# A recommender's attention over a history, one core: the order of VectorE's work in the steady loop and at the change of group, and the place of the exponential on ScalarE

## The chip, the cores and the metric

The kernel runs on one core of one Trainium2 chip. The metric is the device time of one launch in microseconds (us). The kernel before took 1552.6 us, the median of three runs (1548.59 to 1557.15).

The engines are called by their short names below: PE is TensorE, DVE is VectorE, ACT is ScalarE, POOL is GpSimd, SP is SyncE. Each engine runs its own list of instructions in the order in which the kernel writes it; semaphores (s_keys, s_sum and so on) order the engines against each other, and every wait is written by hand.

## The reference, cut to what matters

There are B = 2048 users with a history of up to T = 200 entries each, and embeddings of E = 64 numbers. Each of the three tables has 12500 rows.

```python
user_emb = user_table[user_id]
q = tag_table[target_tag]
target_artist_emb = artist_table[target_artist]
keys = tag_table[hist_tags] + artist_table[hist_artists]          # B, T, E
qx = jnp.broadcast_to(q[:, None, :], keys.shape)
att_in = jnp.concatenate([qx, keys, qx - keys, qx * keys], axis=-1)
h = prelu(einsum('bti,oi->bto', att_in, att_w0) + att_b0, att_a0)   # 80
h = prelu(einsum('bti,oi->bto', h, att_w1) + att_b1, att_a1)        # 40
score = (einsum('bti,oi->bto', h, att_w2) + att_b2)[..., 0]
mask = jnp.arange(T)[None, :] < seq_lengths[:, None]
att = jax.nn.softmax(jnp.where(mask, score, -1000000000.0), axis=1)
hist_att = einsum('bt,bte->be', att, keys)                          # the weighted sum
feat = concatenate([user_emb, q, target_artist_emb, hist_att], axis=1)
z = prelu(feat @ mlp_w0.T + mlp_b0, mlp_a0)
z = prelu(z @ mlp_w1.T + mlp_b1, mlp_a1)
return sigmoid((z @ mlp_w2.T + mlp_b2)[:, 0])
```

Most ids of a history lie outside the tables, and JAX clips an index to the table: they all read the last row. The kernel therefore treats the real ids one by one and the rest of a history as one entry that counts as often as it occurs.

## The kernel before, in words

**Tiling.** The kernel sorts the users by how many slots they need and cuts them into 16 groups of 128, one user per partition. A group is worked off in passes of eight slots per user; groups have 15, 12, 11, 11, 10, 9, 9, 8, 7, 6, 6, 5, 4, 3, 2 and 2 passes after one another, 120 in all. A pass has two halves k = 0 and 1 of four slots each, and there is one set of tiles for each half.

**One pass.** SP copies the row numbers of a half into a small tile (stage). POOL gathers four rows of the bank (the tables in DRAM) into got, one indirect DMA for each slot; got has one buffer for each half, so POOL waits for DVE's fill of the half before (s_summed, counted up by L1182) until it may write the next rows. ACT lifts the rows into the key tile (lift, L648 and L649). DVE's fill adds up pairs (L1182) and multiplies by the query (L1188). PE transposes the keys (L802); ACT copies them out (turn, L638), and also into held (hold, L633), from which the weighted sum is taken. PE runs layer 0 (L808) on top of what ACT has put into its tile from c_q (L624), the share of the query. ACT computes neg (relu0, L661), DVE hid (prelu0, L1200, 81 partitions x 512). PE runs layer 1, ACT relu1 (L665), DVE prelu1 (L1200, 128x256), PE layer 2. When both halves are there, DVE makes the scores and the least of the running softmax (L1216, L1219), ACT the exponential (exp, L669 and L671). DVE then weighs: the times (prob of the ninth slot, L1225), the product of held and prob (part, L1230) and the sum over the slots into held's ninth place (add_up, L1237). held has two sets, by the parity of the pass.

**Lists and setup.** What rows a pass reads is a list of eight for each user. extract (L1156) makes one: the eight greatest of the user's codes (L1164), a cast, their removal (L1170) and a mask (L1173). In the loop DVE makes one list per pass for the next group; the first group makes its own as well. Before a group's first list DVE turns the ids into codes: setup_ids (L1097) and setup_slots (L1126). The first pass of a group may be shorter; its number of slots and the group's last pass are read from small tables into registers (look_ahead on DVE, two loads at L347 and L363; ACT has the same with four).

**A change of group.** The function group writes each engine's list for the last half of the old group, the first pass and the first half of the second pass of the new one, and then the loop over the rest, so that the groups run into one another. DVE has there, besides the pass, look_ahead, the small MLP of the group before the last (mlp_...), finish (the division by the sum of the weights), fresh (a new start of the softmax) and the setup of the next group. SP can load the next group's row of ids only after the setup of the group before (s_setup).

**What sets the order.** It is the order of the calls in group, on each engine by itself. In the loop DVE runs:

```python
fill_next(0, g, i); prelu0(1, i - 1); extract(g + 1, i - first, 1)
prelu1(1, i - 1); fill_next(1, g, i); prelu0(0, i)
scores(i - 1, ...); weigh(i - 1, ...); prelu1(0, i); add_up(i - 1)
```

and ACT runs lift, relu0, step, relu1 for each half, where the step of the second half is base, hold, exp, turn. ACT's hold of pass i waits for the sum of pass i - 1 (s_sum), since the sum reads what hold writes.

## Time and profile before

| | |
|---|---|
| median of three runs | 1552.6 us |
| profiled execution, its own time | 1550.34 us |
| its span | 1548.5 us |
| mean granted clock of PE | 0.607 of full speed |
| busy PE | 1124.1 us, 73% |
| busy DVE | 1091.9 us, 71% |
| busy POOL | 918.4 us, 59% |
| busy ACT | 770.3 us, 50% |

The span goes from the first to the last instruction of the profiled execution. Matmuls overlap and their ends are modelled, so a busy PE is not PE at its peak. POOL's time between two gathers does not count as busy. The first part of the span (up to about 120 us) is the setup, in which the users are sorted and the bank is written; the 16 groups follow. In the rows below a number in square brackets is the idle time of the engine just before the instruction, and the name behind the arrow what ended it; "issue" means that nothing in the profile ended it. A row with x2 holds two instructions.

### The profile page before, as it was taken

The numbers are of one execution on the slowest core, as the hardware profiler recorded it, in microseconds if no ns is written. First come the engines' busy times: TensorE is split into PE (matmuls) and PEld (weight loads), VectorE is DVE, ScalarE is ACT, GpSimd is POOL, SyncE is SP. The second block draws the span as 40 slices with busy tenths as digits, with TensorE's granted clock in tenths as the row PEclk, the third lists the DMA queues.
The fourth block names the chain that finished last, engine by engine and source line by source line (L and its number), as shares of the span: only waits on it lengthen the run. The fifth ranks groups of instructions, "written<-read, shape, count | busy, mean of one in ns | idle before, by whom it ended". The sixth has DMA issues, their size and how long they took to land. (4 is left out here: it accounts for less than half of the span.)

```text
span 1548.5 us, 22824 instructions
## 1 busy us (share of the span) xinstructions
PE 1124.1 (73%) x3593; PEld 569.1 (37%) x3594; DVE 1091.9 (71%) x3135; ACT 770.3 (50%) x2086; POOL 918.4 (59%) x967
## 2 busy tenths in 40 slices
PE   0014888869969878868877969879686969677655
PEld 0002343334434434434444434434343434334332
DVE  3816778677777777768767777677777777767765
ACT  2402555545545555554555545545454545455442
POOL 7733776657757746756766647657474647455510
PEclk9999555555565565565555565555556565666675
DMA  7881111411211111111111101112021102011110
GB/s 274 220 308 20 26 25 24 32 18 27 29 25 25 28 24 22 25 29 22 26 30 22 33 15 26 30 19 34 15 35 18 31 15 36 15 28 30 27 16 3
DMA packets 83747, 66.16 MB, mean 43 GB/s; under 512 B 60118, under 2 KB 66902, under 8 KB 82966
## 3 DMA queue, kind: packets, MB, share of 16 engines
q0 software_dynamic: 31232, 35.52, 13.0%
q1 hardware_dynamic: 51730, 24.05, 6.1%
q10 hardware_dynamic: 772, 6.47, 1.0%
q14 instruction: 11, 0.09, 0.0%
q8 instruction: 2, 0.03, 0.0%
HBM read 53.82 MB, written 18.04 MB: 46 GB/s over the span
## 5 line engine op out<-in xcount | busy, mean ns | idle before, releaser
L561 POOL DMA_INDIRECT got<-bank,stage x832 | 796.3, 957 | 518.4 <-issue 248.1
L808 PE MATMUL p<-keys_t,w_keys 128*81 128x512 f32 x480 | 454.8, 1049 | 44.8 <-ACT keys_t L638 44.5
L802 PE MATMUL p_t<-ident,keys 128*128 128x128 f32 x960 | 250.4, 412 | 157.7 <-DVE keys L1188 157.7
L825 PEld LDWEIGHTS p_s<-w,hid 128*128 128x128 f32 x960 | 224.5, 299 | 285.0 <-issue 285.0
L815 PE MATMUL p_1s<-hid,w 81*64 81x256 f32 x960 | 255.3, 622 | 6.3 <-DVE hid L1200 6.3
L661 ACT ACTIVATE neg<-p 81x512 f32<-81x512 f32 x240 | 141.6, 590 | 218.4 <-PE p L808 217.8
L802 PEld LDWEIGHTS p_t<-ident,keys 128*128 128x128 f32 x960 | 179.3, 223 | 170.1 <-DVE keys L1188 169.9
L1200 DVE SCALAR_TENSOR_TENSOR hid<-neg,coslopes,p 81x512 f32<-81x512 f32 x240 | 177.4, 739 | 59.1 <-ACT neg L661 58.6
L825 PE MATMUL p_s<-w,hid 128*128 128x2 f32 x960 | 194.2, 307 | 26.1 <-DVE hid L1200 25.0
L638 ACT ACTIVATE keys_t<-p_t 128x512 f32<-128x512 f32 x240 | 141.0, 588 | 90.1 <-PE p_t L802 90.1
L1200 DVE SCALAR_TENSOR_TENSOR hid<-neg,coslopes,p_1s 128x256 f32<-128x256 f32 x240 | 114.3, 476 | 95.0 <-ACT neg L665 95.0
L808 PEld LDWEIGHTS p<-keys_t,w_keys 128*81 128x81 f32 x480 | 80.3, 226 | 216.9 <-issue 216.9
L633 ACT ACTIVATE held<-keys 128x256 f32 x240 | 98.9, 412 | 116.5 <-DVE keys L1188 110.8
L1182 DVE SCALAR_TENSOR_TENSOR keys<-got,pair 128x64 f32<-128x64 f32 x416 | 98.6, 278 | 70.0 <-ACT keys L649 69.5
L1237 DVE TENSOR_REDUCE held<-part 128x585 f32 x120 | 142.1, 1184 | 0.0
L624 ACT ACTIVATE p<-c_q 81x512 f32 (+1 forms) x240 | 141.2, 588 | 0.0
L1188 DVE TENSOR_TENSOR keys<-keys,query 128x256 f32<-128x256 f32 x240 | 102.3, 426 | 32.9 <-DVE keys L1182 2.8
L665 ACT ACTIVATE neg<-p_1s 128x256 f32<-128x256 f32 x240 | 91.6, 382 | 60.3 <-PE p_1s L815 60.2
L1230 DVE TENSOR_TENSOR part<-held,prob 128x585 f32<-128x585 f32 x120 | 92.5, 771 | 37.5 <-DVE prob L1225 37.5
L648 ACT ACTIVATE pair<-slot_pair 128x2 f32 x240 | 48.1, 200 | 127.2 <-issue 78.0
L815 PEld LDWEIGHTS p_1s<-hid,w 81*64 81x64 f32 x960 | 70.4, 195 | 79.1 <-issue 44.8
L1164 DVE MAX8 top<-codes 128x8 f32<-128x400 f32 x137 | 77.9, 568 | 1.1 <-issue 0.4
(169 smaller groups left out, 850.7 us busy)
## 6 DMA issues: line engine op xcount, KB each, us to landing
got<-bank,stage POOLq DMA_INDIRECT x832, 2.4
bank<-main SPq DMA_DIRECT2D x2, 3104.0 KB
group_row<-sorted_rows SPq DMA_DIRECT2D x17, 204.0 KB
stage<-slot_rows SPq DMA_DIRECT2D x208, 2.0 KB
row_sb<-hist SPq DMA_DIRECT2D x4, 800.0 KB, 27.7
bank<-tag_table SPq DMA_DIRECT2D x1, 3125.0 KB
bank<-artist_table SPq DMA_DIRECT2D x1, 3125.0 KB
main<-tag_table ACTq DMA_DIRECT2D x1, 3104.0 KB
```

Of the source, the lines that this page charges most:

```text
L561: pool.indirect_dma_start(out=tile[k][:, t, :], out_offset=None, in_=bank, in_offset=bass.IndirectOffsetOnAxis(ap=by[k][:, t:t + 1].bitcas ...
L624: act.activation(p_0[k][0:X0, :].rearrange("x (t b) -> x t b", b=P), c_q[:, bass.ds(g % 2, 1), :].broadcast_to([X0, CHUNK, P]), ACT.Copy)
L633: act.activation(held[:, bass.ds((i % 2) * (PASS + 1) + k * CHUNK, CHUNK), 0:E], keys[k][:, :, E:P], ACT.Copy) \
L638: act.activation(keys_t[k][:, :], p_t[k][:, :], ACT.Copy).then_inc(s_keys_t[k], 1)
L661: act.activation(neg_0[k][:, :], p_0[k][0:X0, :], ACT.Relu, scale=-1.0).then_inc(s_neg0[k], 1)
L802: mm = pe.transpose(p_t[k][:, t * P:(t + 1) * P], keys[k][:, t, :], ident[:, :])
L808: pe.matmul(p_0[k][0:X0, :], w_keys[:, :], keys_t[k][:, :], start=False, stop=True, skip_group_check=True).then_inc(s_l0[k], 1)
L815: mm = pe.matmul(p_1[k][s * HALF_P:(s + 1) * HALF_P, :], w_1[:, :], by_parity[:, s], start=True, stop=True)
L825: mm = pe.matmul(p_s[:, c:c + 2], hid_1[k][:, t * P // 2:(t + 2) * P // 2], w_2[:, :], start=True, stop=True)
L1188: dve.tensor_tensor(keys[k][:, :, 0:E], keys[k][:, :, E:P], asked.broadcast_to([P, CHUNK, E]), ALU.mult) \
L1200: dve.scalar_tensor_tensor(hid, neg, coslope, x, ALU.mult, ALU.add).then_inc(done, 1)
L1237: dve.tensor_reduce(so_far, part[:, :, :].rearrange("p t e -> p e t"), AX_X, ALU.add).then_inc(s_sum, 1)
```

## The change

The weighted sum is put off. In the loop, product and sum of pass i - 2 stand where pass i's first half begins: the product behind fill_next(0, i), the sum behind prelu0(1, i - 1). They stood behind the scores of pass i - 1 before. At a change of group the same holds: the sum of the old group's last pass but one stands behind the first fill of the new group, that of its last pass behind the first fill of the second pass. ACT's hold of pass i now waits for the product of pass i - 2 (s_part, begun one ahead), and no longer for a sum. The times are taken out of weigh and run once for each group, for its first pass; the other passes multiplied by one there.

extract has two halves, extract_top and extract_rows; in the loop the first stands behind fill_next(1, i), the second behind the scores. setup_ids has five parts (signs, some, ids, stamps, codes), which with setup_slots make six; signs, some and ids now stand in the first pass of a group, stamps and codes in the second. DVE's look_ahead stands behind prelu1(1, first - 1). ACT's exp stands behind the copy of the transposed keys of the second half, not between hold and that copy.

The core of the diff (signs, some, ids, stamps and codes hold the instructions of setup_ids unchanged):

```diff
-                    act.wait_ge(s_sum, i)
+                    act.wait_ge(s_part, i)
...
-                step(1, first, g, first - 1 if before else None)
+                step(1, first, g)
+                if before:
+                    exp(first - 1)
...
-                    step(1, i, g, i - 1)
+                    step(1, i, g)
+                    exp(i - 1)
...
-            def weigh(i, g, n):
+            def times(i, g):
+
+                dve.wait_ge(s_planned, 1)
+                dve.wait_ge(s_prob, i + 1)
+                dve.tensor_tensor(prob[:, 0:1], prob[:, 0:1], slot_times[:, bass.ds(g % 2, 1)], ALU.mult) \
+                    .then_inc(s_timed, 1)
+
+            def weigh(i, g):
                 weighed = held[:, bass.ds((i % 2) * (PASS + 1), PASS + 1), :]
...
                 dve.wait_ge(s_sum, i + 1)
-                dve.wait_ge(s_timed, i + 1)
+                dve.wait_ge(s_timed, g + 1)
...
             def add_up(i):
...
-                dve.wait_ge(s_part, i + 1)
+                dve.wait_ge(s_part, i + 2)
...
                 fill_first(0, g, first)
                 if before:
+                    weigh(older_pass, g - 1)
                     prelu0(1, first - 1)
-                look_ahead(g)
+                    add_up(older_pass)
+                setup_signs(g + 1)
                 if before:
                     prelu1(1, first - 1)
+                look_ahead(g)
                 fill_first(1, g, first)
+                setup_some(g + 1)
                 prelu0(0, first)
...
                     scores(first - 1, g - 1, r_ago, n_ago)
+                setup_ids(g + 1)
                 if older:
                     mlp_home(g - 2)
-                if before:
-                    weigh(first - 1, g - 1, n_ago)
-                if older:
                     mlp_prelu1(g - 2)
                 prelu1(0, first)
-                if before:
-                    add_up(first - 1)
 
                 fill_next(0, g, second)
                 if older:
                     mlp_result(g - 2)
+                if before:
+                    weigh(first - 1, g - 1)
                 prelu0(1, first)
                 if before:
+                    add_up(first - 1)
                     finish(g - 1, first)
...
-                setup_ids(g + 1)
+                setup_stamps(g + 1)
                 prelu1(1, first)
                 fill_next(1, g, second)
+                setup_codes(g + 1)
                 prelu0(0, second)
                 scores(first, g, r, 0)
...
-                weigh(first, g, 0)
                 prelu1(0, second)
+                times(first, g)
                 extract(g + 1, 0, 1)
-                add_up(first)
...
                         fill_next(0, g, i)
+                        weigh(i - 2, g)
                         prelu0(1, i - 1)
-                        extract(g + 1, i - first, 1)
+                        add_up(i - 2)
                         prelu1(1, i - 1)
                         fill_next(1, g, i)
+                        extract_top(g + 1, 1)
                         prelu0(0, i)
                         scores(i - 1, g, r, i - 1 - first)
+                        extract_rows(g + 1, i - first, 1)
                         if not before:
                             extract(0, i + SOON, 0)
-                        weigh(i - 1, g, i - 1 - first)
                         prelu1(0, i)
-                        add_up(i - 1)
```

The next two pieces show DVE's order at the head of the loop, before and then after; ISA rows are register and wait instructions without work, hid_01 is the layer-0 result of the second half of the pass before, keys0 the first half of this pass.

```order
L1182 SCALAR_TENSOR_TENSOR keys0<-got0,pair0 128x64 x2
L1188 TENSOR_TENSOR keys0<-keys0,query 128x4x64
L1200 SCALAR_TENSOR_TENSOR hid_01<-neg_01,coslopes,p_01 81x512
L1164 MAX top<-codes 128x8
L1165 ISA
L1169 CAST top_int<-top 128x8
L1170 MATCH_REPLACE codes<-top,codes 128x400
L1173 ISA
L1173 TENSOR_SCALAR slot_rows<-top_int 128x8
L1200 SCALAR_TENSOR_TENSOR hid_11<-neg_11,coslopes,p_1s 128x256
```

After the change, at the same place on DVE:

```order
L1202 SCALAR_TENSOR_TENSOR keys0<-got0,pair0 128x64 x2
L1208 TENSOR_TENSOR keys0<-keys0,query 128x4x64
L1251 REGISTER_ALU
L1254 ISA
L1254 TENSOR_TENSOR part<-held,prob 128x585
L1220 SCALAR_TENSOR_TENSOR hid_01<-neg_01,coslopes,p_01 81x512
L1261 ISA
L1261 TENSOR_REDUCE held<-part 128x65
L1220 SCALAR_TENSOR_TENSOR hid_11<-neg_11,coslopes,p_1s 128x256
```

The list of eight has left the place in front of hid_11, and the product and the sum of an older pass have come there.

The next two pieces show DVE at a change of group, from the old group's last hid_01 to the first pass's second keys, before and after; the two TENSOR_LOAD are look_ahead's register loads.

```order
L1200 SCALAR_TENSOR_TENSOR hid_01<-neg_01,coslopes,p_01 81x512
L347 ISA
L347 TENSOR_LOAD first_pass
L347 ISA x2
L1285 ISA
L363 TENSOR_LOAD rest_even
L363 ISA x2
L1200 SCALAR_TENSOR_TENSOR hid_11<-neg_11,coslopes,p_1s 128x256
L1182 SCALAR_TENSOR_TENSOR keys1<-first_got1,pair1 128x64 x2
L1188 TENSOR_TENSOR keys1<-keys1,query 128x4x64
```

After the change, from the sum behind that hid_01 on:

```order
L1097 TENSOR_SCALAR within<-places,group_row 128x200
L1099 TENSOR_SCALAR minus<-group_row 128x400
L1220 SCALAR_TENSOR_TENSOR hid_11<-neg_11,coslopes,p_1s 128x256
L347 ISA
L347 TENSOR_LOAD first_pass
L347 ISA x2
L1309 ISA
L363 TENSOR_LOAD rest_even
L363 ISA x2
L1202 SCALAR_TENSOR_TENSOR keys1<-first_got1,pair1 128x64 x2
L1208 TENSOR_TENSOR keys1<-keys1,query 128x4x64
L1106 SCALAR_TENSOR_TENSOR some<-within,group_row 128x400
```

The loads have gone from the front of hid_11 to the front of keys1; the signs stand where the loads were, and some follows the keys.

The last two pieces show DVE in the second half of a change, from the end of setup_slots to the first of the next group's lists, before and after.

```order
L1225 TENSOR_TENSOR prob<-prob,slot_times 128x1
L1230 ISA
L1230 TENSOR_TENSOR part<-held,prob 128x585
L1200 SCALAR_TENSOR_TENSOR hid_10<-neg_10,coslopes,p_1s 128x256
L1164 MAX top<-codes 128x8
L1165 ISA
L1169 CAST top_int<-top 128x8
L1170 MATCH_REPLACE codes<-top,codes 128x400
L1173 REGISTER_ALU
L1173 TENSOR_SCALAR slot_rows<-top_int 128x8
L1237 ISA
L1237 TENSOR_REDUCE held<-part 128x65
```

After the change:

```order
L1220 SCALAR_TENSOR_TENSOR hid_10<-neg_10,coslopes,p_1s 128x256
L1245 ISA
L1245 TENSOR_TENSOR prob<-prob,slot_times 128x1
L1176 MAX top<-codes 128x8
L1177 ISA
L1185 CAST top_int<-top 128x8
L1186 MATCH_REPLACE codes<-top,codes 128x400
L1189 REGISTER_ALU
L1189 TENSOR_SCALAR slot_rows<-top_int 128x8
L1176 MAX top<-codes 128x8
```

The product and the sum of the first pass have left this stretch; only the times remain, now behind hid_10.

## Rows read from the trace of the kernel before

**Rows 1.** Busy time by engine (instructions), PEclk, DMA share, GB/s: a steady stretch.

```profile
340.00:420.00 80.00, 74.32 (x224) 37.96 (x224) 59.36 (x159) 46.86 (x128) 60.29 (x64) 0.50 0.15 27
```

**Rows 2.** Timeline of POOL, one steady pass: start us, duration us, instruction, idle before.

```profile
403.92 0.94 POOL L561 DMA_INDIRECT got<-bank,stage  x1 [0.35 <-issue]
405.16 0.94 POOL L561 DMA_INDIRECT got<-bank,stage  x1 [0.30 <-issue]
...
413.99 0.94 POOL L561 DMA_INDIRECT got<-bank,stage  x1 [0.36 <-issue]
```

**Rows 3.** Timeline of DVE, the same steady pass.

```profile
405.57 0.16 DVE L1173 TENSOR_SCALAR slot_rows<-top_int 128x8 int32 x1
...
408.51 0.74 DVE L1200 SCALAR_TENSOR_TENSOR hid<-neg,coslopes,p 81x512 f32<-81x512 f32 x1 [0.69 <-ACT neg L661]
...
410.08 0.16 DVE L1225 TENSOR_TENSOR prob<-prob,slot_times 128x1 f32<-128x1 f32 x1 [0.56 <-ACT prob L669]
```

**Rows 4.** Timeline of ACT, the same pass and a change of group.

```profile
411.17 0.20 ACT L648 ACTIVATE pair<-slot_pair 128x2 f32 x1 [0.24 <-issue]
...
447.69 0.20 ACT L648 ACTIVATE pair<-slot_pair 128x2 f32 x1 [2.65 <-issue]
...
451.40 0.60 ACT L638 ACTIVATE keys_t<-p_t 128x512 f32<-128x512 f32 x1 [1.63 <-PE p_t L802]
```

**Rows 5.** Timeline of POOL, two changes of group.

```profile
449.38 0.94 POOL L561 DMA_INDIRECT got<-bank,stage  x1 [7.99 <-DVE keys L1182]
...
465.61 0.94 POOL L561 DMA_INDIRECT got<-bank,stage  x1 [4.74 <-DVE keys L1182]
...
1010.70 0.94 POOL L561 DMA_INDIRECT got<-bank,stage  x1 [9.65 <-DVE keys L1182]
```

**Rows 6.** Timeline of DVE, second half of the first of these changes.

```profile
448.12 0.48 DVE L1182 SCALAR_TENSOR_TENSOR keys<-got,pair 128x64 f32<-128x64 f32 x2 [2.89 <-ACT keys L649]
...
451.27 0.32 DVE L1102 TENSOR_SCALAR within<-places,group_row 128x200 f32<-128x200 f32 x1
...
452.80 0.35 DVE L1115 TENSOR_TENSOR coded<-some,stamp 128x200 f32<-128x200 f32 x1
...
458.73 0.15 DVE L1225 TENSOR_TENSOR prob<-prob,slot_times 128x1 f32<-128x1 f32 x1
459.12 0.77 DVE L1230 TENSOR_TENSOR part<-held,prob 128x585 f32<-128x585 f32 x1 [0.24 <-DVE prob L1225]
459.80 0.47 DVE L1200 SCALAR_TENSOR_TENSOR hid<-neg,coslopes,p_1s 128x256 f32<-128x256 f32 x1
...
461.56 1.18 DVE L1237 TENSOR_REDUCE held<-part 128x585 f32 x1
462.66 0.57 DVE L1164 MAX8 top<-codes 128x8 f32<-128x400 f32 x1
...
464.35 0.48 DVE L1182 SCALAR_TENSOR_TENSOR keys<-got,pair 128x64 f32<-128x64 f32 x2
```

**Rows 7.** Timeline of DVE: the start, then the first half of both changes.

```profile
114.61 0.33 DVE L1102 TENSOR_SCALAR within<-places,group_row 128x200 f32<-128x200 f32 x1 [2.06 <-issue]
...
437.21 0.48 DVE L1200 SCALAR_TENSOR_TENSOR hid<-neg,coslopes,p_1s 128x256 f32<-128x256 f32 x1 [2.25 <-ACT neg L665]
...
439.33 0.74 DVE L1200 SCALAR_TENSOR_TENSOR hid<-neg,coslopes,p 81x512 f32<-81x512 f32 x1 [0.69 <-ACT neg L661]
...
1001.54 0.74 DVE L1200 SCALAR_TENSOR_TENSOR hid<-neg,coslopes,p 81x512 f32<-81x512 f32 x1 [0.42 <-ACT neg L661]
```

**Rows 8.** Timeline of PE, first half of both changes.

```profile
442.81 1.06 PE L808 MATMUL p<-keys_t,w_keys 128*81 128x512 f32 x2 [0.93 <-ACT keys_t L638]
...
1004.15 1.06 PE L808 MATMUL p<-keys_t,w_keys 128*81 128x512 f32 x2 [0.69 <-ACT keys_t L638]
```

**Rows 9.** Timeline of POOL, one gather of the first and of the fourth group.

```profile
213.26 0.94 POOL L561 DMA_INDIRECT got<-bank,stage  x1 [1.27 <-DVE keys L1182]
...
621.33 1.18 POOL L561 DMA_INDIRECT got<-bank,stage  x1 [0.30 <-DVE keys L1182]
```

More of the change, by code:

```diff
@@ L373, in half @@
             return nc.s_assert_within(col, 0, REGION - PASS // 2,
-                                      skip_runtime_bounds_check_because="a group has at most PASSES passes")
-        def cell(g, n):
-            col = (g % 2) * PASSES + n
-            return nc.s_assert_within(col, 0, 2 * PASSES - 1,
                                       skip_runtime_bounds_check_because="a group has at most PASSES passes")
@@ L671, in exp, with step @@
                 act.activation(score[:, PASS:PASS + 1], least[:, :], ACT.Copy).then_inc(s_carried, 1)
-            def step(k, i, g, scored=None):
+            def step(k, i, g):
                 base(k, i, g)
                 hold(k, i)
-                if scored is not None:
-                    exp(scored)
                 turn(k, i)
@@ L1095, in _, with setup_signs @@
             dve.wait_ge(s_ground, 3)
-            def setup_ids(g):
-                by_table = [x[:, :].rearrange("p (n t) -> p n t", n=2) for x in (group_row, some)]
+            def setup_signs(g):
                 dve.wait_ge(s_planned, 1)
@@ L1154, in setup_slots, with extract_top @@
                                          ALU.is_ge, ALU.mult).then_inc(s_setup, 1)
-            def extract(g, n, into):
+            def extract_top(g, into):
                 left = (codes_0, codes)[into]
@@ L1166, in extract, with extract_rows @@
                 dve.reg_add(made, made, 1)
+            def extract_rows(g, n, into):
+                left = (codes_0, codes)[into]
                 dve.wait_ge(s_planned, 1)
@@ L1174, in extract @@
                                   ALU.bitwise_and).then_inc((s_slots_0, s_slots)[into], 1)
+            def extract(g, n, into):
+                extract_top(g, into)
+                extract_rows(g, n, into)
             def fill(k, tile, done, count, g, i):
@@ L1277, in mlp_place @@
                 dve.tensor_tensor(results[:, :], results[:, :], pm_home, ALU.add).then_inc(s_placed, 1)
[L1279 removed]
+            from_, until, next_until, slots, next_slots, ago, ago_slots, past = (
                 dve.alloc_register(name)
[L1281 removed]
+                for name in ("from_", "until", "next_until", "slots", "next_slots", "ago", "ago_slots", "past"))
             def look_ahead(g):
@@ L1390, in _ @@
             first, _, _ = bounds(dve, from_, until, slots)
-            n_ago, r_ago = last_pass()
+            n_ago, r_ago, older_pass = last_pass()
+            weigh(older_pass, GROUPS - 1)
             prelu0(1, first - 1)
+            add_up(older_pass)
             mlp_prelu0(GROUPS - 2)
@@ L1397, in _ @@
             mlp_home(GROUPS - 2)
-            weigh(first - 1, GROUPS - 1, n_ago)
+            weigh(first - 1, GROUPS - 1)
             mlp_result(GROUPS - 2)
```

31 lines of the change are left out of this document (21 added, 10 removed).

## The prediction

> **What bounds the kernel now.** I read the busy shares of a long steady stretch first, then one steady pass engine by engine, then a change of group, then the start. In the steady stretch TensorE is busy 74.3 of 80 us at a granted clock of 0.50, the lower level (1.2 GHz), so it looks like the limit, with POOL at only 60.3 [rows 1]. But POOL's busy time leaves out the 0.30 us that stands between two gathers. In a steady pass its gathers follow one another without any other wait: 0.94 us each plus 0.30, and the ninth, the first of the next pass, starts 413.99 - 403.92 = 10.07 us after the first [rows 2]. Eight gathers are eight slots, that is one pass. The last of the first four was done at about 408.6 and ACT lifted their rows at 411.17, after 0.24 us of idleness that no engine ended [rows 4]: it waited for the landing. So a steady pass is as long as POOL's eight gathers, and DVE's own idle times in it (0.69 us for ACT's neg, 0.56 for prob, [rows 3]) cost nothing: the sum that stands in front of the next keys (add_up, 1.18 us, [rows 6]) is hidden behind POOL too.
>
> POOL is not the limit where the group changes. There it stands still twice for DVE's fill, before the third pass's gathers (7.99 us in one change of group, 9.65 in another) and, in the first of these changes, 4.74 before the fourth's [rows 5]. I call the passes at a change L (the last of the old group), F, S and T (the first three of the new one). POOL restarts for T 1.26 us after DVE's fill of S began (448.12 to 449.38, [rows 6, 5]), and for the fourth pass 1.26 us after the fill of T began (464.35 to 465.61). Thirteen changes have this second wait (4.4 to 4.75, one 3.8); the first group has something else: seven waits of 1.27 us in its passes, one shown [rows 9], because DVE makes two lists of eight per pass there.
>
> **The second half of a change, fill of S to fill of T.** DVE works without a stop from 448.12 to 464.35, 16.2 us [rows 6], so every instruction moved out of it counts in full. Out go: the signs, the some and the ids of the setup, 451.27 to 452.80, 1.53 us; the first pass's weighted sum, of which 458.73 to 459.80 = 1.07 us held the times (0.15, which stays) and the product, so 0.92; its add_up, 461.56 to 462.66 = 1.10. Sum out: 3.55. In come L's product (459.12 to 459.80 = 0.68) and add_up (1.10), and the reciprocal right behind that add_up has to wait for it, about 0.2 (the wait of part for prob, 0.24, is the nearest row): 2.0. Net 1.5 us earlier, and POOL restarts that much earlier. Next late is DVE itself: after 14.7 us of work POOL would still have waited about 3.2 of its 4.74 us. ACT's hold now waits for L's product, which ends about 450.4; the copy of the transposed keys behind it comes only at 451.40 [rows 4], so nobody is late. Fourteen changes (the two groups of two passes have the same order on DVE): -21 us. Bounds: 1.0 us each if the split parts bring new gaps of the 0.24 kind, 1.7 if the reciprocal's wait is hidden: -14 to -24.
>
> **The first half, last keys of L to fill of S.** Two moves work against each other. L-1's add_up no longer stands in front of F's first fill, which is then held by ACT's lift: some 0.3 us earlier. L-1's product, its sum and the signs move into the 2.25 us in which DVE waited for ACT's neg [rows 7]; 0.7 + 1.1 + 0.5 fits, with TensorE's layer before it 0.2 earlier. But DVE's two register loads (look_ahead) lay in that same wait and now stand behind prelu1 of L, in front of F's second fill, in the open. No row shows them alone. At the start two such loads stand in a gap of 2.06 us [rows 7]; on ACT four stand in 2.65 [rows 4], 1.3 for two. Counted from the start of prelu1, part of which covers them, that is 1.1 to 1.9 us of delay; I take 1.4, nearer ACT's row, since the gap at the start holds waits and register moves besides. With the moved some (0.48) and the 0.2 of lead, DVE's hid of F is 1.0 to 1.3 us later than 439.33.
>
> What hangs on it: the small MLP product on TensorE, layer 1 of F behind it, layer 0 of F's second half (L808), the queries and ACT's lift of S. In the shown change hid starts 10.05 us and L808 6.57 us before POOL's restart at 449.38, and L808 waited 0.93 us for keys_t [rows 7, 8], which stood behind exp (0.4 us, now after it): slack of about 1.2, so the start of S comes about 0.2 us earlier. In the other shown change hid starts only 9.16 us before the restart at 1010.70 and L808 6.55 [rows 7, 8]: there about 0.8 is lost. Eight of the thirteen changes are of the first kind, five of the second: on average 0.2 us, +3 us in all. Bounds: -0.4 each (loads at 1.1, all of the first kind) to +0.9 (loads at 1.9): -6 to +13.
>
 By that, two cost 1.2 (an estimate) and the first half would gain 1 us in all instead of losing 3; DVE's own gap of 2.06 at the start speaks for more, and no run here times one load alone.
>
> **The first group.** DVE's pass has 10.97 us there, POOL waits 1.27 in place of 0.30. After the change the times and prob's wait are gone from the pass and the add_up no longer stands in the circle that returns to TensorE's layer 1. That circle is: hid, scores, least, the list's second half, the second list, prelu1, fill, product, prelu0 on DVE (6.2 us by the rows of a steady pass), then layer 1 and 0 and ACT's neg (3.7): 9.9 us, under POOL's 10.05. Seven waits of 0.97 and two of 0.3 could go, 7.4 us; I take 6, since two lists in a row wait for each other. Bounds -4 to -7.4.
>
> **Steady passes.** Product, sum and list move, none is added; exp goes behind ACT's second copy, which lets TensorE's layer 0 start 0.2 to 0.3 us earlier. POOL's eight gathers are unchanged and the landing still ends the wait, so 0 for some 75 passes. If POOL were not there, the new circle would take about 9.3 us. The tail loses nothing and may gain 1 us, since the product of its first pass no longer stands before two lists: -1 (0 to -1.2).
>
> **Sum.** -21 + 3 - 6 - 1 = -25 us. The profiled execution took 1550.3 us (span 1548.5), so 1525; the median of the runs is 2.3 above it, and I put the change on that: 1528. With all ends together it is -38 to -5, that is 1514 to 1548.
>
> **Rivals.**
> The register loads eat the gain. If every change is of the second kind with loads at 1.9, the first half loses 1.4 and with splits at the bad end the second gains 1.2: 1546 to 1553, no measurable change. For it: the 2.06 row. Against: ACT's 2.65 for four.
>
> The higher clock is lost. L808 at the change took 1.06 us [rows 8], the level of 2.4 GHz; TensorE had worked almost without a gap in the six us up to 440. At the steady level it takes twice that, and with the small products in front of c_q the chain is 1.2 us longer: 14 x 1.2 = +17, 1545. For it: the waits in front of DVE's second fill thin TensorE out just there. Against: its work up to 440 keeps its order and moves by 0.2 us only.
>
> Gathers slow down (the side of slower). A stretch of the fourth group has gathers of 1.05 to 1.25 us, one shown [rows 9], and passes of 10.5 us. If the shifted phase of DVE brings this into the steady passes, each costs 0.5: 75 x 0.5 = +38, 1566. It decides from 50 of 75 passes on. Against: only 36 of 884 gathers took over 1.02 us, and the slow stretch began behind a POOL stall that DVE had no part in.
> The Trainium skill, "SBUF — State Buffer", section "Who interferes with whom", says that DVE in its two-port modes (copy, cast, tensor_scalar) and GpSimd lock each other out of a shared port pair, and a software DMA's descriptors with it; the setup's signs and every list would then slow the gathers they fall on. By that rule this rival is likely; but the gather at 405.16 took 0.94 us with the list's tensor_scalar (405.57) inside it [rows 2, 3], no more than its neighbours.
>
> The pace is not POOL's. If the 10.07 us were DVE's circle after all, passes would fall to 9.3: 75 x 0.75 = -56 more, 1472. Against it: the 0.30 us never grows in a steady pass.
>
> **Chances.** Forecast 0.63 (its own range 1514 to 1543); register loads 0.15; clock 0.10; slow gathers 0.08; pace 0.04. The range of 8 in 10 takes the forecast's, the clock's and most of the loads': 1510 to 1550. This kernel's times tell a change from none at about 0.5% (7.8 us). Faster: forecast and pace, 0.67; same: loads and clock, 0.24 with a little given away; slower: 0.09.
>
> **What would show it.** Right: POOL's wait before the fourth pass at about 3.2 in place of 4.74, its restart 14.7 us after the fill of S began, no 1.27 left in the first group, steady passes still at 10.05. In the first half, hid of F about 1 us later and the distance from L's second fill to POOL's restart unchanged within 0.5. Wrong: steady passes off 10.05 by more than 0.1, a distance in the first half grown by more than 1 us, or L808 at the change at 2.0 us.

## The result: 1.1% faster, by less than forecast, and the profile after

The changed kernel took 1536.67 us (median of seven runs, 1531.41 to 1542.41) against 1550.67 us of the kernel before (seven runs, 1547.18 to 1557.15): ratio 0.9891, 95% interval 0.987 to 0.9911. That is 14.0 us less; the forecast was 25 less, with a range that holds the result.

The profiled execution of the changed kernel was the longest of its seven (1542.41 us, span 1540.5). Its first fill comes at 129.55 us, 6.8 us later than in the profile before (122.75); the work ahead of that is the same, and in the experiments below this start lies between 123 and 131 us. So the profiles are compared from the first fill on: 1424.2 us before, 1409.5 after, 14.7 less, close to the medians. The starts of DVE's 240 fills (two for each pass, read from the timeline) cut this stretch, up to the issue of the output's DMA, into five kinds of pieces that add up to it:

| us, from fill to fill | before | after | measured | forecast |
|---|---|---|---|---|
| first group, up to its last fill | 173.9 | 167.7 | -6.2 | -6 |
| 15 first halves of a change (L's last fill to S's first) | 307.1 | 309.1 | +2.0 | +3 |
| 15 second halves (S's first fill to T's first) | 222.0 | 210.9 | -11.1 | -21 |
| 13 steady stretches (T's first fill to the group's last) | 691.2 | 692.0 | +0.8 | 0 |
| behind the last fill | 29.9 | 29.8 | -0.1 | -1 |
| sum | 1424.2 | 1409.5 | -14.7 | -25 |

(For the two groups of two passes the second half ends with the group's last fill.) Four of the five terms came out within 1.0 us of what was worked; two of them, the first halves and the steady stretches, partly by luck, as the part on the prediction says. The second half was mis-sized by a factor of two.

The change of group of which [rows 5 to 8] show the first, after the change. POOL, timeline:

```profile
213.79 0.94 POOL L556 DMA_INDIRECT got<-bank,stage  x1 [0.31 <-issue]
...
449.35 0.94 POOL L556 DMA_INDIRECT got<-bank,stage  x1 [6.68 <-DVE keys L1202]
...
465.04 1.35 POOL L556 DMA_INDIRECT got<-bank,stage  x1 [3.93 <-DVE keys L1202]
```

The 1.27 us waits of the first group [rows 9] are gone. From restart to restart it is 15.69 us, 16.23 before [rows 5]. The 3.93 us that POOL waits before the second restart were forecast as 3.2 (4.74 before). And the gather behind the second restart takes 1.35 us; in the profile before it takes 0.94 in each of the twelve changes with enough passes to be compared, after the change 1.35 in each.

DVE in that second half, timeline:

```profile
448.10 0.48 DVE L1202 SCALAR_TENSOR_TENSOR keys<-got,pair 128x64 f32<-128x64 f32 x2 [3.97 <-ACT keys L644]
...
449.43 0.29 DVE L1296 TENSOR_SCALAR in_col<-col_ids,home_cur,result 128x16 f32<-128x16 f32 x1
449.80 0.77 DVE L1254 TENSOR_TENSOR part<-held,prob 128x585 f32<-128x585 f32 x1
...
451.14 1.20 DVE L1261 TENSOR_REDUCE held<-part 128x585 f32 x1
452.56 0.16 DVE L1267 RECIPROCAL inv_sum<-held 128x1 f32 x1 [0.22 <-DVE held L1261]
...
461.49 0.15 DVE L1189 TENSOR_SCALAR slot_rows<-top_int 128x8 int32 x1
462.24 0.58 DVE L1176 MAX8 top<-codes 128x8 f32<-128x400 f32 x1 [0.61 <-DVE slot_rows L1189]
...
463.55 0.16 DVE L1189 TENSOR_SCALAR slot_rows<-top_int 128x8 int32 x1
463.78 0.48 DVE L1202 SCALAR_TENSOR_TENSOR keys<-got,pair 128x64 f32<-128x64 f32 x2
464.80 0.77 DVE L1254 TENSOR_TENSOR part<-held,prob 128x585 f32<-128x585 f32 x1
```

DVE no longer works without a stop: it waits 0.22 us for the sum before the reciprocal, as forecast, but also 0.61 us for the first list before it can begin the second. In the later changes this second wait is 0.36 to 0.39. Before the change add_up lay between the two lists and covered it [rows 6]. A later change shows both orders without the longer wait. DVE before the change:

```profile
1182.35 0.48 DVE L1182 SCALAR_TENSOR_TENSOR keys<-got,pair 128x64 f32<-128x64 f32 x2 [2.85 <-ACT keys L649]
...
1183.88 0.73 DVE L1200 SCALAR_TENSOR_TENSOR hid<-neg,coslopes,p 81x512 f32<-81x512 f32 x1
1184.54 0.15 DVE L1243 RECIPROCAL inv_sum<-held 128x1 f32 x1
...
1194.51 0.57 DVE L1164 MAX8 top<-codes 128x8 f32<-128x400 f32 x1
...
1195.88 1.18 DVE L1237 TENSOR_REDUCE held<-part 128x585 f32 x1
1196.97 0.57 DVE L1164 MAX8 top<-codes 128x8 f32<-128x400 f32 x1
...
1198.42 0.48 DVE L1182 SCALAR_TENSOR_TENSOR keys<-got,pair 128x64 f32<-128x64 f32 x2
```

The same stretch after the change:

```profile
1175.43 0.48 DVE L1202 SCALAR_TENSOR_TENSOR keys<-got,pair 128x64 f32<-128x64 f32 x2 [3.93 <-ACT keys L644]
...
1177.82 0.74 DVE L1220 SCALAR_TENSOR_TENSOR hid<-neg,coslopes,p 81x512 f32<-81x512 f32 x1
...
1179.89 0.16 DVE L1267 RECIPROCAL inv_sum<-held 128x1 f32 x1 [0.22 <-DVE held L1261]
...
1187.35 0.57 DVE L1176 MAX8 top<-codes 128x8 f32<-128x400 f32 x1
...
1189.18 0.58 DVE L1176 MAX8 top<-codes 128x8 f32<-128x400 f32 x1 [0.36 <-DVE slot_rows L1189]
...
1190.71 0.48 DVE L1202 SCALAR_TENSOR_TENSOR keys<-got,pair 128x64 f32<-128x64 f32 x2
```

DVE in the first half:

```profile
437.39 0.48 DVE L1220 SCALAR_TENSOR_TENSOR hid<-neg,coslopes,p_1s 128x256 f32<-128x256 f32 x1
439.08 0.48 DVE L1202 SCALAR_TENSOR_TENSOR keys<-first_got,pair 128x64 f32<-128x64 f32 x2 [1.20 <-issue]
...
440.52 0.74 DVE L1220 SCALAR_TENSOR_TENSOR hid<-neg,coslopes,p 81x512 f32<-81x512 f32 x1
```

The two register loads stand in the open: 1.20 us without work that no engine ended, where fill followed prelu1 directly before.

PE in the first half of this change and of a later one:

```profile
442.57 1.06 PE L804 MATMUL p<-keys_t,w_keys 128*81 128x512 f32 x2
...
1374.35 2.00 PE L804 MATMUL p<-keys_t,w_keys 128*81 128x512 f32 x2
```

Layer 0 hardly waits now: 0.16 us at most (0.93 and 0.69 before [rows 8]). But in four of the fifteen changes it runs at the lower clock, 1.86 to 2.00 us for the two instructions; before it was one (1.75). The granted clock is 1.00 of full speed in the first row and 0.50, the lower level, in the second.

ACT, end of the first half:

```profile
444.65 0.36 ACT L680 ACTIVATE c_q<-p_q,b 81x128 f32 x1 [0.28 <-PE p_q L843]
447.66 0.20 ACT L643 ACTIVATE pair<-slot_pair 128x2 f32 x1 [2.65 <-issue]
```

ACT's own four loads still stand between c_q and the lift of S, 2.65 us as in [rows 4].

### The profile page after: what moved, and what is told of

Read it like the earlier page. It is cut to its first block, busy times and chain, and to the rows that moved or that the text cites. A ratio compares the mean times of both kernels' runs of the same rounds, so it can differ in the third digit from the quotient of the medians.

```text
span 1540.5 us, 22689 instructions
## 1 busy us (share of the span) xinstructions
PE 1134.8 (74%) x3593; PEld 571.7 (37%) x3594; DVE 1092.3 (71%) x3032; ACT 772.1 (50%) x2086; POOL 931.3 (60%) x967
## 4 chain that ended last, share of the span: by engine, by line
DMA 26%; issue 17%; DVE 15%; POOL 10%; PE 10%; SPq 4%; DVEq 3%; ACT 3%; ACTq 3%; POOLq 0%
DMA got<-bank,stage 17%; POOL got L556 10%; DMA stage<-slot_rows 8%; PE p_1s L811 3%; DVE keys L1202 3%; PE p L804 2%; PE p_t L798 2%; DVE hid L1220 2%; DVE top L1176 2%; DVE keys L1208 1%; SPq L438 1%; DVE held L1261 1%; DMA first_stage<-slot_rows 1%; DVE part L1254 1%; ACTq L359 1%
## 5 line engine op out<-in xcount | busy, mean ns | idle before, releaser
L798 PEld LDWEIGHTS p_t<-ident,keys 128*128 128x128 f32 x960 | 173.1, 217 | 153.8 <-DVE keys L1208 153.3
```

What stands on the lines that cost most here:

```text
L798: mm = pe.transpose(p_t[k][:, t * P:(t + 1) * P], keys[k][:, t, :], ident[:, :])
```

## The experiments

Each ran beside the kernel before on the same chip; its ratio is to that kernel, and compares with 0.9891 (0.987 to 0.9911) of the changed kernel. The pieces from fill to fill are those of the table.

**loads_gap**, the price of DVE's loads:

```diff
                     prelu1(1, first - 1)
-                look_ahead(g)
                 fill_first(1, g, first)
...
                 prelu1(0, first)
+                look_ahead(g)
                 fill_next(0, g, second)
```

> The changed kernel with one edit: DVE's two register loads stand behind prelu1(0, first), where DVE waits 3.9 us for ACT's lift of the second pass. First theory: in the changed kernel these loads lie in the open between the two fills of a group's first pass (6.19 us on average against 4.54 before) and cost about 1.3 us in each of the fourteen changes. Then this distance falls to about 4.9 us, layer 0 at the change gets the higher clock in all changes (four of fourteen did not have it), and the way from the last fill of the old group to the first fill of the second pass falls from 20.3 us by 1.0 to 1.5: 14 to 20 us less in all, about 1517 to 1523 us. Second theory: that way is set behind layer 0 by the small products and ACT's own four loads (2.6 us), and the loads on DVE lie beside it: less than 0.4 us per change, 1531 to 1537 us.

1528.43 us, ratio 0.9836 (0.981 to 0.9862). The distance between the two fills of F falls from 6.19 to 4.90 us, so two loads cost 1.29 in the open; layer 0 has the higher clock in all changes but the first; the first halves fall by 9.4 us, 0.6 each on average, and some 3 of it is the clock, lower in three changes fewer. That is between the two theories: DVE's share of the way is shorter by 1.3, but half of it or more reappears as a wait behind. The second halves are 2.1 us shorter and the steady stretches 3.3 longer.

```profile
1159.12 0.47 DVE L1202 SCALAR_TENSOR_TENSOR keys<-first_got,pair 128x64 f32<-128x64 f32 x2
...
1168.67 0.48 DVE L1202 SCALAR_TENSOR_TENSOR keys<-got,pair 128x64 f32<-128x64 f32 x2 [3.93 <-ACT keys L644]
```

DVE (timeline of this kernel) still waits 3.93 us for ACT, and the loads fit into that. The Trainium skill, "DMA: Bandwidth & Descriptors", section "Latency and other measured facts", gives about 600 ns as the floor for such a load. This case agrees: 1.29 for two is 0.64 each.

**list_cover**, the wait between the lists:

```diff
-                prelu1(0, second)
-                times(first, g)
                 extract(g + 1, 0, 1)
+                prelu1(0, second)
+                times(first, g)
```

> The changed kernel with one edit: prelu1(0, second) and the times stand between the two lists that DVE makes in a change of group, not before both. First theory: two lists in a row lose 0.4 us, because the second waits 0.36 us for the first one's last instruction, which add_up had covered before the change; the way from the first fill of the second pass to the first fill of the third falls from 15.30 to about 14.9 us, 14 x 0.4 = 5 to 6 us less in all, about 1531 us. Second theory: the wait only moves, because hid of prelu1 now comes 1.8 us later and layer 2 and the next transposes with it: no change of that way and 1536 us.

1529.88 us, ratio 0.9849 (0.9819 to 0.9879). S's first fill to T's first: 15.31 us on average in the changed kernel (the twelve changes behind the first that have a T), 15.03 here, and the list behind prelu1 and the times no longer waits. DVE, timeline:

```profile
1180.56 0.16 DVE L1189 TENSOR_SCALAR slot_rows<-top_int 128x8 int32 x1
1180.63 0.48 DVE L1220 SCALAR_TENSOR_TENSOR hid<-neg,coslopes,p_1s 128x256 f32<-128x256 f32 x1
1181.02 0.15 DVE L1245 TENSOR_TENSOR prob<-prob,slot_times 128x1 f32<-128x1 f32 x1
1181.09 0.57 DVE L1176 MAX8 top<-codes 128x8 f32<-128x400 f32 x1
```

The first theory holds, with 0.28 us in place of 0.4: 3.5 us in all second halves. The wait itself is not fixed: in loads_gap and weigh_pad, whose edits lie elsewhere, it is 0.23 in every change, and the way 0.14 shorter. The first halves are 5.2 us shorter too. Two changes fewer had layer 0 at the lower clock in this execution, which makes some 2 us of it; that any of it comes from the edit is not shown.

**weigh_later** and **weigh_pad**, the slow gather:

```diff
                         fill_next(0, g, i)
-                        weigh(i - 2, g)
                         prelu0(1, i - 1)
+                        weigh(i - 2, g)
                         add_up(i - 2)
```

weigh_pad has `dve.tensor_copy(pad[:, :], zeros[:, 0:W])` in front of weigh as well.

> The changed kernel with one edit: in the loop the product of the weighted sum stands behind prelu0(1, i - 1) and not in front of it, the sum directly behind the product. First theory: the product and hid directly behind a fill make the gather that POOL starts at that moment slow: the first gather behind the fill of the third pass takes 1.35 us in all twelve changes looked at, 0.94 before the change. With hid first it takes about 0.94 to 1.0 again, and since POOL waits for nothing from there to the end of the group, 12 x 0.4 = 5 us are gained: about 1531 us. Second theory: the gather is slow for another reason (the stop before it, its queue): it stays at 1.35, and since ACT's hold waits 0.7 us longer for the product the time is 1536 to 1540 us.

> The kernel with the product behind prelu0 (it took 1555.7 us), with one instruction more on DVE in each pass of the loop: a copy of 65 columns between prelu0 and the product, which moves the product some 0.1 us later. First theory: a gather that has the product begin between 0.65 us before and about 0.4 us after its own start is held until the product is over and ends about 1.57 us after the product's start; otherwise it takes 0.94. In that kernel the product begins 0.36 us after the first gather behind the fill of the third pass, which takes 1.94 us in all changes; with the copy the product begins at about 0.48, the gather takes 0.94 to 1.0 again, and the kernel becomes faster by 12 x 1.0 us in spite of the added work: about 1543 us. Second theory: the gather is slow because DVE is busy for long behind the fill: it stays at 1.94 and the time at 1555 to 1560 us.

1555.74 us, ratio 1.0016 (0.9993 to 1.0038), and 1556.65 us, 1.0023 (1.0005 to 1.0041). Both expectations of a gain were wrong: the gather got slower. The second theory of weigh_later fails with it, for the gather did not stay at 1.35. POOL and DVE of weigh_later behind a T's first fill:

```profile
1205.86 1.94 POOL L556 DMA_INDIRECT got<-bank,stage  x1 [4.17 <-DVE keys L1202]
```

```profile
1206.22 0.76 DVE L1254 TENSOR_TENSOR part<-held,prob 128x585 f32<-128x585 f32 x1
```

The gather takes 1.94 us in all twelve changes, and 2.04 in weigh_pad, where the product begins 0.1 us later. It ends 1207.80, 1.58 us after the product's start; in weigh_pad:

```profile
1208.18 2.04 POOL L557 DMA_INDIRECT got<-bank,stage  x1 [4.04 <-DVE keys L1203]
```

```profile
1208.64 0.76 DVE L1255 TENSOR_TENSOR part<-held,prob 128x585 f32<-128x585 f32 x1
```

again 1.58. In the changed kernel it is 464.80 to 466.39, 1.59. Over the fourteen profiles of this study, every gather that started 0.05 to 0.55 us after a product had begun (420 of 420) ended 1.57 to 1.60 us after the product's start; of 603 that started 0.7 to 1.0 after it, none was slow (slow: over 1.0 us). So the product holds a gather until it is over, and 0.8 us more pass to the gather's end.

The product is not alone in this. The fill's multiplication by the query (0.42 us, also two operands in SBUF) holds a gather too: all 189 that started 0.08 to 0.22 us into it were slow and ended 1.24 to 1.26 us after its start. One in the changed kernel, with no product near, on POOL and on DVE:

```profile
1359.95 1.09 POOL L556 DMA_INDIRECT first_got<-bank,first_stage  x1 [0.30 <-issue]
```

```profile
1359.80 0.42 DVE L1208 TENSOR_TENSOR keys<-keys,query 128x256 f32<-128x256 f32 x1
```

A busy DVE alone does not slow a gather: of 1050 that started while hid of layer 1 (prelu1) ran, one operand of which is in PSUM, none was slow. So weigh_pad came out at the time of its second theory, but not for its reason: the end of the gather moved with the product. Of the 963 gathers that started up to 0.6 us before a product, 151 were slow: 109 began within that multiplication by the query, and the other 42, the 24 behind T's fill among them, are all in weigh_later and weigh_pad, where hid of layer 0 (prelu0; in weigh_pad the copy too) stands directly in front of the product. Why the product holds a gather there that began before it stays open.

The price: the sum of POOL's busy gathers is 870.3 us in weigh_later and 881.8 in weigh_pad against 851.1 in the changed kernel and 843.9 before. Of the 19.2 us of gathers that weigh_later has more than the changed kernel, 17.9 show in its time: the first group takes 5.3 us more, the steady stretches 12.6. In weigh_pad it is 25.7 of 30.7.

**exp_back** and **before_exp**, the place of exp. The first undoes it in the changed kernel, the second does it alone in the kernel before:

```diff
-                step(1, first, g, first - 1 if before else None)
+                step(1, first, g)
+                if before:
+                    exp(first - 1)
...
-                    step(1, i, g, i - 1)
+                    step(1, i, g)
+                    exp(i - 1)
```

> The changed kernel with one edit: ACT's exp stands between hold and the copy of the transposed keys again. First theory: its 0.5 us then delay that copy and layer 0 at each change of group (in the changed kernel layer 0 waits for nothing there; before, it waited 0.7 to 1.1 us for the copy), and the way from the last fill of the old group to the first fill of the second pass grows from 20.3 by about 0.5 us: 14 x 0.5 = 7 us, about 1543 us; steady passes stay at 10.05. Second theory: what follows layer 0 sets the way (small products, ACT's loads), and exp lies beside it: 1535 to 1538 us.

> The kernel before with one edit of the change alone: ACT's exp behind the copy of the transposed keys. First theory: it pays only together with the sum that is put off. The product still stands behind the scores and now waits for prob about 0.6 us longer; in the first group, where DVE sets the pass, this lengthens the passes from 10.9 to about 11.5 (15 x 0.5 = 7 us), the steady passes stay at 10.05, and the changes gain and lose about the same: 1556 to 1562 us. Second theory: layer 0 comes earlier at every change and that alone gives the gain that was lost when exp was put back (about 9 us): 1542 to 1547 us.

exp_back: 1545.97 us, ratio 0.995 (0.9933 to 0.9967), so exp's place is worth about 9 of the 14 us. The first halves grow by 8.4 us; layer 0 waits for the copy again, and it has the lower clock in eight of fifteen changes, four more than in the changed kernel, at 1.1 us each about half of the 8.4. (The profiled execution, 1551.65 us, is 5.7 above the median.) PE, timeline:

```profile
1177.11 1.97 PE L803 MATMUL p<-keys_t,w_keys 128*81 128x512 f32 x2 [0.55 <-ACT keys_t L633]
```

before_exp: 1571.98 us, 1.012 (1.0089 to 1.0151): alone, the same edit makes the kernel slower, by more than either theory said and elsewhere: the first group is unchanged (173.2), the steady stretches grow by 13.2 us and the first halves by 6.2. POOL and DVE of one such pass:

```profile
506.26 1.12 POOL L561 DMA_INDIRECT got<-bank,stage  x1 [0.30 <-issue]
507.69 0.94 POOL L561 DMA_INDIRECT got<-bank,stage  x1 [0.30 <-issue]
509.22 0.95 POOL L561 DMA_INDIRECT got<-bank,stage  x1 [0.59 <-issue]
```

```profile
505.32 0.16 DVE L1226 TENSOR_TENSOR prob<-prob,slot_times 128x1 f32<-128x1 f32 x1 [0.96 <-ACT prob L669]
505.80 0.77 DVE L1231 TENSOR_TENSOR part<-held,prob 128x585 f32<-128x585 f32 x1 [0.32 <-DVE prob L1226]
...
507.98 0.47 DVE L1183 SCALAR_TENSOR_TENSOR keys<-got,pair 128x64 f32<-128x64 f32 x2
```

The product waits 0.96 us for prob (0.56 in [rows 3]), a gather now starts while the product runs and takes 1.12, and the next fill is late for POOL by 0.3 (POOL goes on 1.24 us behind the fill's start, as at its restarts, 1.25 there): passes of 10.47 us. The steady pass before had less to spare than I took.

**setup_whole**, the split of the setup: the five parts stand together behind fresh.

```diff
-                setup_signs(g + 1)
...
-                setup_some(g + 1)
...
-                setup_ids(g + 1)
...
+                setup_signs(g + 1)
+                setup_some(g + 1)
+                setup_ids(g + 1)
                 setup_stamps(g + 1)
+                setup_codes(g + 1)
                 prelu1(1, first)
                 fill_next(1, g, second)
-                setup_codes(g + 1)
```

> The changed kernel with one edit: the five parts of setup_ids stand together again at the old place, behind fresh. First theory: every instruction in the second half of a change counts in full; signs, some and ids come back with 1.6 us, the way from the first fill of the second pass to that of the third grows from 15.3 to about 16.9, the first half gains at most 0.3 us (some no longer stands before hid), and the time grows by 14 x 1.3 to 1.6: 1555 to 1559 us, slower than before the change. Second theory: the gaps that the parts brought take most of it back: 15.3 grows by less than 0.8 and the time is 1541 to 1547 us.

1558.51 us, ratio 1.0041 (1.0023 to 1.0059). S's first fill to T's first grows to 16.7 us, the second halves by 23.1 in all, 1.4 each where there is a T and 2.4 in each of the two groups of two passes: what was moved out counts nearly in full, as the first theory has it. The first halves give 11.7 back (the forecast of 0.3 each was too small; some 3 of it is the clock, lower in the first change alone), and the steady stretches grow by 8.5.

**sum_back**, the weighted sum at its old places:

```diff
                         fill_next(0, g, i)
-                        weigh(i - 2, g)
                         prelu0(1, i - 1)
-                        add_up(i - 2)
...
                             extract(0, i + SOON, 0)
+                        weigh(i - 1, g)
                         prelu1(0, i)
+                        add_up(i - 1)
```

and likewise in the change of group.

> The changed kernel with the weighted sum at its old places again (product and sum of a pass behind its scores, at the changes of group too); times once per group, the setup in parts, the list in halves, the loads and exp stay as changed. First theory: putting the sum off pays in the first group alone (its passes go back to about 10.9 us, +7) and costs elsewhere: the gather behind the fill of the third pass goes from 1.35 back to 0.94 us (-5), and the second half of a change loses the reciprocal's wait and gets the sum between its two lists back (15.3 to about 14.9, -5), so the time stays within 5 us of the changed kernel: 1531 to 1541. Second theory: with the sum between the scores and the next keys DVE is late in the steady passes and in the first half of a change: 10 us or more slower, 1547 to 1555 us.

1561.58 us, ratio 1.005 (1.0027 to 1.0072): the first theory falls. The gather behind T's fill is at 0.94 again, as it said; but the first group costs 11.9 us, not 7, the first halves 3.0, and the second halves 2.5 more and not less. With exp behind the copy, a product that follows the scores has a longer wait for prob (0.96 us in before_exp). So exp's new place needs the sum that is put off: without it the kernel is slower than before, with the rest of the change (here) or alone (before_exp). The other way round the sum put off with exp at its old place (exp_back) is still faster than before.

**act_spread, best1, best2, best3**, from what the rows on ACT point to. act_spread spreads ACT's loads, best1 is loads_gap, list_cover and act_spread together, best2 is act_spread and list_cover with stamps and codes moved, best3 moves ACT's exp at a change once more, behind relu1(0, first):

```diff
+                look_until(g)
                 if before:
                     relu1(1, first - 1)
                 lift_first(1, g, r, first)
+                look_slots(g)
+                look_landed(g, 0)
                 relu0(0, first)
...
                 relu1(0, first)
+                look_landed(g, 1)
                 if older:
                     mlp_exp(g - 2)
                 queries(g + 1)
-                look_ahead(g)
```

```diff
                 prelu1(0, first)
+                setup_stamps(g + 1)
+                setup_codes(g + 1)
 
                 fill_next(0, g, second)
```

> The changed kernel with one edit: ACT's four register loads of a change of group, which stand in one block behind the queries, are spread over places where ACT waits anyway (one before relu1 of the old group's last half, two before relu0(0, first), one before mlp_exp). First theory: the first half of a change is set by ACT: it lifts the second pass's keys only 2.61 us after c_q, and its own loads fill that time. Then the way from the last fill of the old group to the first fill of the second pass falls from 20.3 us by 2.2 to 2.6: 31 to 36 us less in all, about 1502 us; the way to the fill of the third pass stays at 15.3. Second theory: the loads only show up at their new places (relu0 or c_q later) or the lift then waits for something else: 0 to 10 us less, 1527 to 1537 us.

> Three edits of the changed kernel together: DVE's loads behind prelu1(0, first), prelu1(0, second) and the times between the two lists, ACT's loads spread. First theory: the three add up, since they lie on one way one after another: 10 us of the DVE loads, 6 of the lists and 31 to 36 of ACT's: 1484 to 1490 us. Second theory: once ACT's loads are gone the second pass's lift is released by ACT's own queue or the landing, so that DVE's loads bring nothing more: 1495 to 1500 us.

> The changed kernel with ACT's loads spread (1503.2 us so far), prelu1(0, second) between the two lists, and stamps and codes of the setup in front of the second pass's first fill; DVE's loads stay where the change has put them. First theory: in the kernel with ACT's loads spread DVE still waits 1.47 us for that fill, and stamps and codes (0.56 + 0.9 us) fit into this wait, so that the way from the first fill of the second pass to that of the third falls from 15.3 to about 13.6 with the way before it unchanged at 17.3: 14 x 1.7 = 24 us less than 1503, 1479 to 1483 us. Second theory: what leaves the second half comes back as a later first fill: 1495 to 1503 us.

> The kernel best2 with one edit: ACT's exp at a change of group stands behind relu1(0, first), where ACT waits 0.58 us for the last small product, and no longer in front of mlp_x1. First theory: ACT's chain from mlp_x1 over the small product and the queries to the lift of the second pass starts 0.5 us earlier: 14 x 0.3 to 0.5 = 4 to 7 us less than best2. Second theory: that chain is held by layer 0 of the first pass's second half on PE, which comes before the small product: no difference from best2 (within 2 us).

act_spread: 1503.24 us, ratio 0.9682 (0.9654 to 0.971). The lift of S follows c_q at once; ACT, timeline:

```profile
1150.12 0.36 ACT L680 ACTIVATE c_q<-p_q,b 81x128 f32 x1 [0.29 <-PE p_q L848]
1150.62 0.20 ACT L643 ACTIVATE pair<-slot_pair 128x2 f32 x1
```

The first halves fall by 44.4 us (some 3 of it the clock, lower in one change here); 6.9 of it come back in the steady stretches, where more gathers are slow (POOL's busy gathers sum to 860.9 us, 851.1 in the changed kernel). best1: 1501.51 us, 0.9668 (0.9643 to 0.9694), no more than act_spread alone within the intervals: its second theory holds, though the time is 1.5 us above its range. DVE's loads bring nothing once ACT's are gone, since a first half (L's last fill to S's first, the last change left out) takes 17.51 us there and 17.32 in act_spread.

best2: 1474.62 us, 0.9483 (0.9454 to 0.9512); best3: 1469.58 us, 0.946 (0.9432 to 0.9488). S's first fill to T's first takes 13.6 us in both. POOL and DVE of best3 at a change:

```profile
1130.89 0.94 POOL L556 DMA_INDIRECT got<-bank,stage  x1 [3.25 <-DVE keys L1207]
...
1144.52 1.36 POOL L556 DMA_INDIRECT got<-bank,stage  x1 [3.14 <-DVE keys L1207]
```

```profile
1128.93 0.63 DVE L1140 SCALAR_TENSOR_TENSOR coded<-minus,coded 128x200 f32<-128x200 f32 x2
1129.64 0.48 DVE L1207 SCALAR_TENSOR_TENSOR keys<-got,pair 128x64 f32<-128x64 f32 x2
```

stamps and codes lie in what was DVE's wait, and DVE goes from them straight into the fill. Whether exp's last move adds anything is unclear: the intervals overlap, and both profiles take 1342.0 us from the first fill on. Both kernels beat the changed one by about 4%.

## Why the prediction was right in direction and short in size

**What bounds the kernel** was right: POOL in the steady passes, DVE's fills at a change.

**The first half** came out at +2.0 for +3. The mechanism is the one named: the loads cost 1.29 us (1.4 taken, 1.1 to 1.9 as bounds), and exp's new place gave much of it back (exp_back). That the number is so close is luck: it holds some 3 us of a lower clock in three changes more than before, and list_cover, weigh_later and weigh_pad, with the same order there, took 303.9, 306.1 and 304.8 us in their profiles, less than the 307.1 before. The bounds, -6 to +13, hold for all of them. What I did not see was that the way ends in ACT's own loads; 2.65 us of them stood in [rows 4], and I used that row for a price only.

**The first group** came out at -6.2 for -6, its 1.27 us waits gone.

**The second half** failed, in the step "Net 1.5 us earlier" with bounds 1.0 to 1.7: measured 0.8 on average (16.12 to 15.31). By the rows of the later change above (1182.35 to 1198.42 before, 1175.43 to 1190.71 after) some 3.6 us went out, as worked. But what came in was more than 2.0: product and gap 0.86 (fill to hid), sum with the reciprocal's wait 1.41 (hid to reciprocal), 0.46 between the two lists and 0.08 behind the second. The step asked what each moved instruction costs, and not what it covered where it stood: add_up between the two lists hid the wait of one for the other. list_cover shows 0.28 of the missing 0.7; the rest stands in the rows only. The count was off as well: the sum took fourteen changes at 1.5 us, but only thirteen have a third pass, and the two groups of two passes gained 0.14 each.

**Gathers slow down**, a rival at 0.08, was right in its mechanism and wrong in its place. It costs 0.41 us behind T's fill in each of twelve changes, 4.9 us. That the steady stretches still come out at +0.8 for 0 is luck again: the slow stretch of the fourth group [rows 9] did not come back, and that group's steady stretch alone is 2.9 us shorter. In before_exp and weigh_later the steady stretches grow by 13.2 and 12.6 us, a third of the rival's price. My argument against it was that a gather with the list's tensor_scalar inside takes 0.94 us. That is true, but I had tested the wrong instruction: the product and the fill's multiplication hold it.

**The higher clock is lost**, at 0.10, came partly: four of fifteen changes in the profile of the changed kernel, 1 us each, so one of the signs of being wrong (L808 at 2.0 us) did appear. The rival ties it to the loads, and this is not borne out. With them in the gap one change is left, but in act_spread, setup_whole, sum_back, weigh_later and weigh_pad, where they stay in the open, it is one as well, in list_cover two, in best2 three and in best3 five. What decides it stays open.

## What to carry to other kernels

Before an instruction is moved, ask what it covered where it stood: two dependent pieces that become neighbours bring a wait that no row of before shows. When an engine off the bound is idle with "issue" as the cause right in front of the instruction everyone waits for, look there first: spreading four register loads was worth more than the whole change. An edit that moves a product of two SBUF operands against a gather of another engine has to be timed, since its place within that gather decides.

## What the runs showed of the hardware that was not expected

A DVE product of two SBUF operands (128x585, 0.77 us) holds a GpSimd gather that starts 0.05 to 0.55 us into it: 420 of 420 ended 1.57 to 1.60 us after the product's start, up to 1.5 us for 0.94. A shorter one (128x256, 0.42 us) does the same: 189 of 189 that started 0.08 to 0.22 us into it ended 1.24 to 1.26 us after its start. The Trainium skill, "SBUF — State Buffer", section "Who interferes with whom", says that a DVE instruction with two SBUF inputs contends with a GpSimd instruction that reads SBUF; these runs agree. It also tells of a probe in which tensor_tensor did not stall a DMA, and infers a reason for it; these gathers, indirect DMAs that GpSimd issues, were stalled by one.
